# Where the preparation units stand in the cross-attention schedule of a two-layer decoder

## The chip, the cores and the metric

The kernel runs on one core of a Trainium2 chip. The time is the device time of one execution in microseconds; the median of three runs is given. The profile is of one execution.

## What is computed

Two decoder layers on x of shape (16, 256, 128), with a context of shape (16, 1601, 96) for each of the 16 batches:

```python
x = _layernorm(x + _L0_attn_ref(x, ...))           # self attention, 16 heads of 8
x = _layernorm(x + _L0_xattn_ref(x, ctx_768, ...)) # cross attention, 1601 keys
x = _layernorm(x + _L0_ffn_ref(x, ...))            # experts
x = _layernorm(x + _L1_attn_ref(x, ...))           # state space scan
x = _layernorm(x + _L1_xattn_ref(x, ctx_768, ...)) # cross attention, 1601 keys
x = _layernorm(x + _L1_ffn_ref(x, ...))            # feed forward
```

and in cross attention, for each batch:

```python
q = x @ w_q + b_q; k = context @ w_k + b_k; v = context @ w_v + b_v   # 16 heads of 8
weights = softmax(einsum('bqhd,bkhd->bhqk', q, k) / sqrt(8))
out = einsum('bhqk,bkhd->bqhd', weights, v) @ w_o + b_o
```

## The kernel before

`attention` (from L180 on) is one program for three stages: self attention, cross attention of layer 0 and cross attention of layer 1. x stays in SBUF for the whole kernel. Each engine walks the same list of units, made by `Attention._schedule` (L87) and cut into one list per batch by `plan`. Units synchronise by semaphores, and each engine does its share of a unit in the order of the list. A unit never overtakes another on its engine.

In cross attention a batch has 56 slots (`s`), 14 (`u`) for each of four groups of four heads (`g`). Slot t of one batch is iteration time t; an entry with a time below zero is done in an earlier iteration for a coming batch, one at 56 or above in a later one. Within a slot, units are sorted by rank: B, A, PV, MT, then all others, and among equals older batches first. The units:

- A (16 per group, so slots 2, 9, 16 and so on hold two): the products of queries with 401 keys for two heads, in bf16 parts (L506), of which VectorE takes the row maxima (L689) out of one of two banks of the PSUM `ring`.
- B (one per slot): the scores, transposed, with the maxima folded in, L540; two head units, each in one of three `sT` banks; ScalarE takes their exponential into `Pr` (L625). A B waits until the bank three units back is read, so until the first exponential of the slot before.
- PV (every odd slot): weights times V into `oT` (L559), for the exponentials of earlier slots. EV: ScalarE copies `oT` out at a group's end (L633).
- MT and ROWS: VectorE takes the minimum over blocks (L694), POOL splits it into three bf16 parts (L434 to L440), TensorE transposes them into the ring (L522, MT), ScalarE copies them to `mst` (L611), and SP sends them by DMA into `Q` (L397, ROWS). The first B of a group waits for that DMA (`max_rows`).
- Preparation of the next batch: XT (L465) transposes x, Q (L477) projects it, SPLIT_Q splits it on POOL into bf16 parts, STACK_Q is nine DMAs on SP; CT 0 to 2 (L473) transpose the context, K 0 to 2 (L484) project keys (VectorE copy L662), SPLIT_K on POOL (L313 to L319), STACK_K nine DMAs for each group, V 0 to 2 (L490) project values (VectorE copy L673).
- The end of a batch: OX (L569) transposes `oT` copies back for two groups, VectorE divides (L704, L706); ONT (L575) and OUT (L580, L582) project; VectorE adds x and takes statistics (L712 to L720), POOL the inverse root (L443, L445), VectorE normalises (LN, L725).

XT, Q, CT, K, V, A, OX, ONT, OUT and MT all pass through the two ring banks in turn: `slot_free` (L298) makes TensorE wait until the unit two before in the ring order has been read by its reader (`reader`: A, Q, K, V, OX, OUT by VectorE; XT, CT, MT, ONT by ScalarE).

`parts_of` (L284) puts batches 1 to 12 in a loop of two batches per round; the others are written out.

Before the change the even slots of a batch hold, behind B and A: 0 XT, 2 Q, 4 OX1 of the batch before, 6 CT0, 8 CT1, 10 MT1 and CT2, 12 K0, 14 K1, 16 K2, 18 ONT, 20 OUT, 22 V0, 24 MT2 and V1, 26 V2, 32 OX0, 38 MT3, 52 MT0. The odd slots hold B, A and PV.

Of the kernel before, what the change touches and what calls it, by code (L numbers as in the profile page):

```python
# [26 lines left out]
ROWS = P // 2  # L27
# [17 lines left out]
class Attention:  # L45
# [41 lines left out]
    def _schedule(self):  # L87
        s, u = self.slots, self.slots // QUADS
        out = []
        if self.cross:  # L90
            for g in range(QUADS):
                out += [(g * u - u - 5 + a * u // 16, ("A", g, a)) for a in range(16)]
                out += [(g * u - 4, ("MT", g)), (g * u - 2, ("ROWS", g))]
            out += [(-s, ("XT", 0)), (-s + 2, ("Q", 0)), (-s + 2, ("SPLIT_Q",))]
            out += [(-s + 6 + 2 * n, ("CT", n)) for n in range(3)]
            out += [(-s + 12 + 2 * n, ("K", n)) for n in range(3)]
            out += [(-s + 12 + 2 * self.split_of[j], ("SPLIT_K", j)) for j in range(len(self.ksplit))]
            out += [(-s + 22 + 2 * n, ("V", n)) for n in range(3)]
            out += [(-s + 8, ("STACK_Q",))]
            out += [(-s + at, ("STACK_K", g)) for g, at in enumerate((26, 30, 44, s + 1))]  # L100
            out += [(-2 * s + 27, ("LOAD_X",)), (-2 * s + 27, ("LOAD_C",))]
            end = 4
        else:
            for g in range(QUADS):
                out += [(g * u - s + a, ("A", g, a)) for a in range(2)]
                out += [(g * u - 5, ("MT", g)), (g * u - 5, ("ROWS", g))]
            out += [(-2 * s, ("XT", 0)), (-2 * s + 1, ("Q", 0)), (-2 * s + 1, ("SPLIT_Q",)), (-2 * s + 2, ("K", 0)),
                    (-2 * s + 2, ("SPLIT_K", 0)), (-2 * s + 4, ("V", 0)), (-3 * s + 4, ("LOAD_X",)),
                    (-2 * s + 3, ("STACK_Q",)), (-2 * s + 3, ("STACK_K", 0))]
            end = 2  # L110
        for g in range(QUADS):
            for cp in range(self.cps):
                for k in range(2):
                    out.append((g * u + 2 * cp + k, ("B", g, cp, k)))
                out.append((g * u + 2 * cp + 3, ("PV", g, cp)))
            out.append((g * u + u + 1, ("EV", g)))
        for half in range(2):
            out.append((2 * u * (half + 1) + end, ("OX", half)))
        out += [(s + (18 if self.cross else 4), ("ONT", 0)), (s + (20 if self.cross else 6), ("OUT", 0)),
                (s + (21 if self.cross else 7), ("LN",))]  # L120
        rank = {op: n for n, op in enumerate(("B", "A", "PV", "MT"))}
        return sorted(out, key=lambda e: (e[0], rank.get(e[1][0], 9)))

# [1606 lines left out]
```

## Time and profile before

| what | value |
|---|---|
| median of three runs | 4318.72 us (4313.16 to 4322.22) |
| the profiled execution | 4318.72 us |
| its span, first to last instruction | 4316.8 us |
| mean granted TensorE clock | 0.946 |
| busy TensorE / VectorE / ScalarE / POOL | 82% / 67% / 55% / 24% |

The span is what the profile's rows add up to. Busy shares are means over all stages: the two cross-attention stages fill some 1.6 ms each. A row of the timeline is a run of like instructions: its start, its duration, engine, source line, operands, count, and in brackets how long the engine was idle before it and what ended that.

### The profile page before, as it was taken

What the parts mean: (1) busy time and instruction counts of PE and PEld (TensorE: products, weight loads), DVE (VectorE), ACT (ScalarE), POOL (GpSimd) and SP (SyncE); (2) the same over time, 40 slices, a digit from 0 to 9 for tenths busy, and PEclk for the clock granted to TensorE, in tenths of its full rate; (3) what the DMA queues carried; (4) which work ended last, traced back from release to release, by engine and by line L of the source; (5) the groups of instructions that cost most, each with busy time, mean ns of one, the idle gap of its engine ahead of it and who ended that gap; (6) DMA issues with size and microseconds to landing.
All of it is one profiled execution on the core that took longest, in us unless ns stands there. A gap on an engine that the chain in (4) does not pass through costs nothing. (4 is left out here: it accounts for less than half of the span.)

```text
span 4316.8 us, 109832 instructions
## 1 busy us (share of the span) xinstructions
PE 3539.8 (82%) x39651; PEld 1868.4 (43%) x39651; DVE 2899.7 (67%) x3938; ACT 2369.1 (55%) x4687; POOL 1031.3 (24%) x1818
## 2 busy tenths in 40 slices
PE   4777588888888888887699583888888888888887
PEld 2444244343444444443466481444444444444435
DVE  4555777676777777774544696777777777677753
ACT  2445266666666656665233440666666666566663
POOL 3333322121222212121366002232121222221200
PEclk9899699999999999999799795999999999999998
DMA  2221222222222222221000002222322222223200
GB/s 74 53 62 43 62 59 63 55 53 56 55 53 50 49 58 65 58 49 26 1 0 0 1 0 56 55 49 52 71 50 58 53 56 54 50 49 70 49 16 25
DMA packets 222497, 200.15 MB, mean 46 GB/s; under 512 B 86918, under 2 KB 184444, under 8 KB 221964
## 3 DMA queue, kind: packets, MB, share of 16 engines
q1 hardware_dynamic: 221964, 193.04, 19.1%
q8 instruction: 335, 5.49, 0.5%
q14 instruction: 198, 1.62, 0.1%
HBM read 25.59 MB, written 2.10 MB: 6 GB/s over the span
## 5 line engine op out<-in xcount | busy, mean ns | idle before, releaser
L689 DVE TENSOR_REDUCE cross_nm<-cross_ring 128x2 f32<-128x802 f32 x2048 | 1992.6, 991 | 687.8 <-PE cross_ring L506 675.7
L625 ACT ACTIVATE cross_Pr<-cross_sT 128x512 f32<-128x512 f32 (+1 forms) x3584 | 1833.5, 563 | 1059.8 <-PE cross_sT L540 1058.7
L540 PE MATMUL cross_sT<-cross_Q,cross_K 64*128 64x256 bf16 x13312 | 1057.4, 276 | 243.5 <-ACT cross_Pr L625 206.2
L540 PEld LDWEIGHTS cross_sT<-cross_Q,cross_K 64*128 64x128 bf16 x13312 | 515.4, 96 | 937.6 <-ACT cross_Pr L625 789.6
L559 PE MATMUL cross_oT<-cross_Pr,cross_V 128*9 128x256 f32 x13312 | 902.7, 384 | 0.3 <-issue 0.3
L506 PE MATMUL cross_ring<-cross_K,cross_Q 64*128 64x401 bf16 x4096 | 672.2, 340 | 45.5 <-DVE cross_nm L689 17.6
L559 PEld LDWEIGHTS cross_oT<-cross_Pr,cross_V 128*9 128x9 f32 x13312 | 277.4, 90 | 386.6 <-issue 149.4
L434 POOL TENSOR_TENSOR cross_mp<-cross_nm,cross_one 128x8 bf16<-128x8 f32 x128 | 25.8, 202 | 1698.5 <-DVE cross_nm L694 1698.5
L506 PEld LDWEIGHTS cross_ring<-cross_K,cross_Q 64*128 64x128 bf16 x4096 | 201.1, 95 | 181.6 <-DVE cross_nm L689 101.8
L698 DVE TENSOR_REDUCE self_nm<-self_ring 128x4 f32<-128x1024 f32 x128 | 156.6, 1224 | 136.8 <-PE self_ring L513 136.8
L1241 DVE TENSOR_TENSOR moe_rc<-moe_r,moe_bank 128x512 f32<-128x512 f32 x128 | 87.8, 686 | 169.4 <-ACT moe_r L1132 169.4
L1013 POOL TENSOR_TENSOR moe_hh<-moe_r,moe_rc 128x512 f32<-128x512 f32 x128 | 162.4, 1270 | 156.0 <-DVE moe_rc L1241 155.3
L1132 ACT ACTIVATE moe_r<-moe_bank 128x512 f32<-128x512 f32 x144 | 86.0, 598 | 194.7 <-PE moe_bank L1071 193.5
L625 ACT ACTIVATE self_Pr<-self_sT 128x512 f32<-128x512 f32 x256 | 138.7, 594 | 96.8 <-PE self_sT L540 96.6
L1083 PEld LDWEIGHTS moe_bank<-moe_down,moe_hh 128*128 128x128 f32 x1152 | 150.6, 191 | 55.8 <-issue 47.4
L1382 PE MATMUL ssm_bank<-ssm_diag,ssm_state 128*128 x1024 | 125.1, 282 | 53.8 <-DVE ssm_state L1480 53.8
L313 POOL TENSOR_TENSOR cross_kparts<-cross_kf,cross_one 128x512 bf16<-128x512 f32 x120 | 102.3, 853 | 225.3 <-DVE cross_kf L662 216.7
L490 PE MATMUL cross_ring<-cross_wv,cross_cT 97*128 97x128 f32 (+1 forms) x832 | 122.4, 293 | 39.7 <-DVE cross_nm L689 26.3
L1083 PE MATMUL moe_bank<-moe_down,moe_hh 128*128 128x128 f32 x1152 | 152.6, 275 | 0.5 <-POOL moe_hh L1013 0.5
L1071 PE MATMUL moe_bank<-moe_xT,moe_up 128*128 (+1 forms) x288 | 147.5, 594 | 1.4 <-ACT moe_cT L1125 1.4
L1382 PEld LDWEIGHTS ssm_bank<-ssm_diag,ssm_state 128*128 128x128 f32 x1024 | 119.3, 195 | 59.6 <-issue 50.8
L1480 DVE TENSOR_TENSOR_SCAN ssm_state<-ssm_decay,ssm_dtu 128x2048 f32<-128x2048 f32 x32 | 139.2, 4404 | 4.4 <-PE ssm_bank L1382 2.3
(326 smaller groups left out, 3235.4 us busy)
## 6 DMA issues: line engine op xcount, KB each, us to landing
cross_K<-cross_kparts SPq DMA_DIRECT2D x1152, 100.1 KB, 2.3
cross_C<-in_ctx_dram SPq DMA_DIRECT2D x32, 576.0 KB
cross_Q<-cross_qparts SPq DMA_DIRECT2D x288, 64.0 KB, 2.1
self_Q<-self_qparts SPq DMA_DIRECT2D x144, 64.0 KB, 2.1
self_K<-self_kparts SPq DMA_DIRECT2D x144, 64.0 KB, 2.1
cross_xs<-X SPq DMA_DIRECT2D x32, 128.0 KB, 2.1
X<-in_x_dram SPq DMA_DIRECT2D x4, 512.0 KB, 6.0
self_xs<-X SPq DMA_DIRECT2D x16, 128.0 KB, 2.1
```

The costliest lines, as they stand in the source:

```text
L490: mm = pe.matmul(R[0:r, (c - lo) * D:(c - lo + 1) * D], cT[0:KD, s:s + r], wv[:, :], start=True, stop=True)
L506: mm = pe.matmul(R[:, 512 * j:512 * j + cfg.block], Q[ROWS * j:ROWS * (j + 1), pair, 0, t * P:(t + 1) * P], K[ROWS * j:ROWS * (j + 1), pai ...
L540: mm = pe.matmul(sT[0:r, cfg.sT_bank(rb, u + j), (c % 2) * S:(c % 2 + 1) * S], K[ROWS * j:ROWS * (j + 1), pair, t, s:s + r], Q[ROWS * j:RO ...
L559: mm = pe.matmul(oT[32 * j:32 * j + VR, 0:S], V[0:r, rb % VB, c, 4 * g + j, :], Pr[0:r, slot, (c % 2) * S:(c % 2 + 1) * S], start=(c == 0) ...
L625: act.activation(Pr[0:r, u % NPR, 0:nc_ * S], sT[0:r, cfg.sT_bank(rb, u), 0:nc_ * S], ACT.Exp).then_inc(exped, 1)
L689: dve.tensor_reduce(nm4[:, g % 2, t, :, pk, blk], R.rearrange("p (j n) -> p j n", j=2)[:, :, 0:cfg.block], AX.X, ALU.max, negate=True).the ...
L698: dve.tensor_reduce(nm[:, g % 2, :, :, a].rearrange("p t j -> p j t"), R.rearrange("p (j t n) -> p j t n", j=2, t=QT), AX.X, ALU.max, nega ...
L1013: pool.tensor_tensor(hh[:, q, :], r[:, q, :], rc[:, q, :], ALU.mult).then_inc(hidden, 1)
L1071: pe.matmul(bank[:, m % 2, :], up[:, m, :], xb, start=True, stop=True).then_inc(up_done, 1)
L1083: mm = pe.matmul(bank[:, 4, t * D:(t + 1) * D], hh[:, m % 3, t * P:(t + 1) * P], down[:, m, :], start=(m == 0 and t == 0), stop=(m == NCH ...
L1382: return pe.matmul(bank[:, tile // BT, (tile % BT) * D:(tile % BT + 1) * D], lhs, rhs, start=first and tile % BT == 0, stop=True, skip_gro ...
L1480: dve.tensor_tensor_scan(state[:, h, :], decay[:, h, :], dtu[:, h * HALF:(h + 1) * HALF], 0.0, ALU.mult, ALU.add).then_inc(scanned, 1)
```

## The change

It gives other times to the units of cross attention in the schedule. `end` (the delay of OX behind its second group) goes from 4 to 3, ONT, OUT and LN follow it at `s + end + 2`, `+ 4` and `+ 5`; for self attention, whose `end` is 2, these are s + 4, s + 6 and s + 7 as before. After the change a batch holds, behind B, A and PV if the slot has one: 1 CT0, 2 CT1, 3 OX1 of the batch before and CT2, 5 ONT and XT, 7 OUT and Q, 9 K0, 10 K1, 11 MT1 and K2, 25 MT2, 28 V0, 31 OX0 and V1, 34 V2, 39 MT3, 53 MT0. STACK_Q moves from slot 8 to 13; ROWS, STACK_K and the loads stay where they were. SPLIT_Q and SPLIT_K move with Q and K.

```diff
--- before.py
+++ after.py
@@ -90,16 +90,16 @@
         if self.cross:
             for g in range(QUADS):
                 out += [(g * u - u - 5 + a * u // 16, ("A", g, a)) for a in range(16)]
-                out += [(g * u - 4, ("MT", g)), (g * u - 2, ("ROWS", g))]
-            out += [(-s, ("XT", 0)), (-s + 2, ("Q", 0)), (-s + 2, ("SPLIT_Q",))]
-            out += [(-s + 6 + 2 * n, ("CT", n)) for n in range(3)]
-            out += [(-s + 12 + 2 * n, ("K", n)) for n in range(3)]
-            out += [(-s + 12 + 2 * self.split_of[j], ("SPLIT_K", j)) for j in range(len(self.ksplit))]
-            out += [(-s + 22 + 2 * n, ("V", n)) for n in range(3)]
-            out += [(-s + 8, ("STACK_Q",))]
+                out += [(g * u - 3, ("MT", g)), (g * u - 2, ("ROWS", g))]
+            out += [(-s + 1 + n, ("CT", n)) for n in range(3)]
+            out += [(-s + 5, ("XT", 0)), (-s + 7, ("Q", 0)), (-s + 7, ("SPLIT_Q",))]
+            out += [(-s + 9 + n, ("K", n)) for n in range(3)]
+            out += [(-s + 9 + self.split_of[j], ("SPLIT_K", j)) for j in range(len(self.ksplit))]
+            out += [(-s + 28 + 3 * n, ("V", n)) for n in range(3)]
+            out += [(-s + 13, ("STACK_Q",))]
             out += [(-s + at, ("STACK_K", g)) for g, at in enumerate((26, 30, 44, s + 1))]
             out += [(-2 * s + 27, ("LOAD_X",)), (-2 * s + 27, ("LOAD_C",))]
-            end = 4
+            end = 3
         else:
             for g in range(QUADS):
                 out += [(g * u - s + a, ("A", g, a)) for a in range(2)]
@@ -116,8 +116,7 @@
             out.append((g * u + u + 1, ("EV", g)))
         for half in range(2):
             out.append((2 * u * (half + 1) + end, ("OX", half)))
-        out += [(s + (18 if self.cross else 4), ("ONT", 0)), (s + (20 if self.cross else 6), ("OUT", 0)),
-                (s + (21 if self.cross else 7), ("LN",))]
+        out += [(s + end + 2, ("ONT", 0)), (s + end + 4, ("OUT", 0)), (s + end + 5, ("LN",))]
         rank = {op: n for n, op in enumerate(("B", "A", "PV", "MT"))}
         return sorted(out, key=lambda e: (e[0], rank.get(e[1][0], 9)))
```

## Rows read from the trace of the kernel before

**Rows 1.** The page: busy us (share) of the engines; the group of L689 (mean ns).

```profile
PE 3539.8 (82%) x39651; PEld 1868.4 (43%) x39651; DVE 2899.7 (67%) x3938; ACT 2369.1 (55%) x4687; POOL 1031.3 (24%) x1818
...
L689 DVE TENSOR_REDUCE cross_nm<-cross_ring 128x2 f32<-128x802 f32 x2048 | 1992.6, 991 | 687.8 <-PE cross_ring L506 675.7
```

**Rows 2.** Timeline of TensorE, plain slots: start us, duration us, instructions, [idle before].

```profile
847.94 0.61 PE L540 MATMUL cross_sT<-cross_Q,cross_K 64*128 64x256 bf16 x8
...
849.32 0.61 PE L540 MATMUL cross_sT<-cross_Q,cross_K 64*128 64x256 bf16 x8 [0.59 <-ACT cross_Pr L625]
...
850.03 1.05 PE L559 MATMUL cross_oT<-cross_Pr,cross_V 128*9 128x256 f32 x16
851.01 0.61 PE L540 MATMUL cross_sT<-cross_Q,cross_K 64*128 64x256 bf16 x8
...
852.39 0.61 PE L540 MATMUL cross_sT<-cross_Q,cross_K 64*128 64x256 bf16 x8 [0.59 <-ACT cross_Pr L625]
```

**Rows 3.** Timeline of ScalarE, the same stretch.

```profile
848.67 1.08 ACT L625 ACTIVATE cross_Pr<-cross_sT 128x512 f32<-128x512 f32 x2 [0.75 <-PE cross_sT L540]
```

**Rows 4.** Windows of one batch, and after a loop gap: us, busy (instructions), clock.

```profile
1269.68:1321.37 51.69, 46.96 (x555) 23.54 (x551) 38.14 (x53) 31.35 (x65) 19.26 (x30) 1.00 0.18 42
1321.37:1363.00 41.63, 35.24 (x492) 16.01 (x488) 32.04 (x37) 29.62 (x60) 1.62 (x8) 1.00 0.33 75
782.55:793.77 11.22, 10.25 (x70) 3.72 (x71) 5.36 (x6) 5.00 (x10) 1.95 (x4) 0.56 0.24 56
```

**Rows 5.** Timeline of TensorE: CT, K1 and OUT in their even slots.

```profile
800.93 0.64 PE L473 MATMUL cross_ring<-ident_f,cross_C 128*96 128x128 f32 x4
...
812.06 1.13 PE L484 MATMUL cross_ring<-cross_cT,cross_wk 97*128 97x512 f32 x2
813.12 0.61 PE L540 MATMUL cross_sT<-cross_Q,cross_K 64*128 64x256 bf16 x8
...
823.05 0.49 PE L580 MATMUL cross_ring<-cross_wo,cross_OnT 128*128 128x128 f32 x2
...
824.72 0.61 PE L540 MATMUL cross_sT<-cross_Q,cross_K 64*128 64x256 bf16 x8
```

**Rows 6.** Timeline of TensorE: extras that waited for a ring bank.

```profile
805.97 0.70 PE L473 MATMUL cross_ring<-ident_f,cross_C 128*96 128x128 f32 x5 [0.84 <-DVE cross_nm L689]
...
816.29 1.29 PE L484 MATMUL cross_ring<-cross_cT,cross_wk 97*128 97x512 f32 x4 [0.92 <-DVE cross_nm L689]
...
829.79 0.34 PE L506 MATMUL cross_ring<-cross_K,cross_Q 64*128 64x401 bf16 x2 [0.57 <-DVE cross_V L673]
...
832.92 1.16 PE L490 MATMUL cross_ring<-cross_wv,cross_cT 97*128 97x128 f32 x8 [0.88 <-DVE cross_nm L689]
...
1274.26 0.70 PE L477 MATMUL cross_ring<-cross_xT,cross_wq 128*128 128x256 f32 x2 [0.91 <-DVE cross_nm L689]
```

**Rows 7.** Timeline of VectorE: the y add of OUT, and LN.

```profile
824.94 0.42 DVE L712 TENSOR_TENSOR cross_y<-cross_ring,X 128x256 f32<-128x256 f32 x1 [0.78 <-PE cross_ring L582]
...
827.31 0.60 DVE L725 TENSOR_SCALAR X<-cross_y,cross_mv,cross_rstd 128x128 f32 x2 [0.21 <-POOL cross_rstd L445]
```

**Rows 8.** The tile qparts: count, duration ns min/median/max.

```profile
L313 POOL TENSOR_TENSOR cross_qparts<-cross_qf,cross_one x30: 612/612/614, 507.7 to 4031.4; 128x256 bf16<-128x256 f32 x30
```

**Rows 9.** Timeline of TensorE: slot 38 with MT3, to the B it serves.

```profile
854.25 0.61 PE L540 MATMUL cross_sT<-cross_Q,cross_K 64*128 64x256 bf16 x8
...
855.33 0.28 PE L522 MATMUL cross_ring<-ident_b,cross_mp 128*32 128x128 bf16 x2 [0.30 <-DVE cross_nm L689]
855.63 0.61 PE L540 MATMUL cross_sT<-cross_Q,cross_K 64*128 64x256 bf16 x8
...
859.86 0.61 PE L540 MATMUL cross_sT<-cross_Q,cross_K 64*128 64x256 bf16 x8
```

**Rows 10.** The tile mst: ScalarE copy (ns) and DMA landing (us).

```profile
L611 ACT ACTIVATE cross_mst<-cross_ring x128: 361/361/372, 498.3 to 4176.6; 32x256 bf16<-32x256 bf16 x128
...
DMA to landing us min/median/max: 1.7/1.8/3.8
```

## Prediction

> **What bounds the kernel now.** First the shares on the page: TensorE is busy 82% of the span and nothing else is above 67%, so the question is what TensorE does and waits for [rows 1]. The chain that ended last lies wholly in the feed-forward stage, and the change touches only cross attention, so that view is no help. The timeline of TensorE inside one batch is.
>
> Read it slot by slot, from one L540 group (B, the scores) to the next. An even slot holds B and A (L506, the row maxima) and lasts 1.38 us (847.94 to 849.32). An odd slot also holds PV (L559): it starts 0.71 into its slot (850.03) and the next B follows its end, 1.69 in all (849.32 to 851.01), with no wait behind it [rows 2]. So B and A occupy 0.71 us, and an even slot has 1.37 - 0.71 = 0.66 us to spare. That length is a chain and not work: 0.73 after B starts, ScalarE begins the first exponential (848.67), which takes 0.54 (half of the 1.08 for two), and 0.1 later a score bank is free for the next B [rows 3]. The row shows this as 0.59 idle until ACT cross_Pr [rows 2]. I call the other units (XT, Q, CT, K, V, OX, ONT, OUT, MT) extras: up to 0.66 us of them is hidden in an even slot, none behind a PV.
>
> The windows of one batch show what the extras cost today: slots 0 to 27 take 51.69 us, slots 28 to 55 take 41.63 us, both at full clock, 93.3 us together [rows 4]. The second half holds only OX0 and two MT; I take 0.25 off for them, which leaves 41.4 for a plain half. So extras cost (51.69 - 41.4) + 0.25 = 10.5 us a batch. Some of that is work beyond 0.66: K1 makes its slot 0.71 + 1.06 = 1.77, OUT 0.71 + 1.67 = 2.38 [rows 5]. The rest are waits for the two ring banks that VectorE empties: 0.84 before CT2, 0.92 before K2, 0.57 before an A behind V0, 0.88 before V1, 0.91 before Q [rows 6].
>
> **The change, part by part.** It adds and removes no instruction. All 19 extras stand in even slots before (17 of the 28). After, four do: CT1 (slot 2), K1 (10), V0 (28), V2 (34). Fifteen come behind PV: CT0 (1), OX1 and CT2 (3), ONT and XT (5), OUT and Q (7), K0 (9), MT1 and K2 (11), MT2 (25), OX0 and V1 (31), MT3 (39), MT0 (53).
>
> What one costs behind PV is its whole stretch, from its start to the next B. K: 1.06 (812.06 to 813.12, busy 1.13). OUT: 1.67 (823.05 to 824.72) [rows 5]. The others are their busy time less 0.06: K2 1.23, V 1.10, Q 0.64, CT2 0.64 [rows 6], CT 0.58 [rows 5], MT 0.22 [rows 9]. OX I take as CT's four transposes, 0.58, and XT and ONT, with two, as 0.38. The ten odd slots add 0.58 + 1.22 + 0.76 + 2.31 + 1.06 + 1.45 + 0.22 + 1.68 + 0.22 + 0.22 = 9.7 us.
>
> In even slots only the excess counts, 0.71 + stretch - 1.37: K1 0.40, V0 0.44, V2 (ten matmuls, so some 1.35) 0.69. Together 1.5.
>
> Waits, by walking the two banks with VectorE's 0.99 us for the read of one A [rows 1]:
> - Slot 2 holds two A, then CT1, which needs the bank of the first, as Q did there with a wait of 0.91 [rows 6]. The second A also waits for ScalarE's copy of CT0, about 0.2. I take 1.1 over plain.
> - Slots 7 to 9. VectorE has the y add and statistics of OUT, Q's read, A1.15's read and LN queued ahead of A2.0. The y add starts 1.89 after OUT does, and LN ends 2.97 after the y add starts, one A read included [rows 5, 7]. With two short PE slots ahead of it K0 waits for A2.0's bank, about 0.6, and A2.1 0.5 before it: 1.1.
> - K1 behind the copy of K0 and V1 behind A3.10: 0.1 each.
>
> After: 9.7 + 1.5 + 2.4 = 13.6 us, against 10.5: **+3.1 us a batch**. The change does take the waits of [rows 6] away, 4.1 us, but it gives up the cover in 13 even slots, and waits return in slots 2 and 9.
>
> Queues that units are moved past. POOL now splits Q (four operations of 0.61 us and a little more, some 2.8 us with their gaps) just ahead of the split of group 1's maxima [rows 8]; by my walk that ends some 2.5 us before MT1, so it costs nothing, and without this cover MT1 and all behind it on TensorE would be late. The splits of K start about 3 slots earlier on POOL and are over before A2.15. SP issues ROWS1 before the nine query copies and not after them: these are wanted at slot 37, so nothing. VectorE's copies delay the A reads behind them, counted above. ScalarE reads CT, ONT, XT behind both exponentials of its slot, when it is idle anyway.
>
> MT one slot later is the delicate step. In slot 39 it would start at 1.70; transposes 0.28, ScalarE 0.36, two handovers of 0.04, landing 1.8 [rows 9, 10]: 4.22 after the slot began. The B that waits for max_rows comes 859.86 - 855.63 = 4.23 after that start now, and 4.23 to 4.45 with MT's 0.22 in the slot. It is covered by 0.01 to 0.23 us, so nothing; if it were not, B and both engines behind it stand. The Trainium skill, DMA: Bandwidth & Descriptors (Anatomy of one DMA), has a fixed cost of about 2.0 us per DMA; by that, as an estimate, B would wait up to 0.2 us three times a batch, some 17 us in all, and the median of 1.8 here stands against it.
>
> The stages. Each has 14 full batches, 14 x 3.1 = 43; its first batch has no OUT (about +0.4), its last only OX, ONT, OUT (about +1.8). At the start VectorE reads K0 only when its own split of Q is done, so having CT ahead costs next to nothing there, and MT0 comes one A read later (0.9). Together 46.5, twice 93 us. In self attention the last three times come out as before. The pause at the end of a loop body and the lower clock behind it (0.56 granted over 11.22 us, so mostly 1.2 GHz) stay; both versions are bound by work there [rows 4]. The profiled execution is itself the median, 4318.72 (its span is 4316.8), so 4318.7 + 93 = **4412 us**.
>
> Bounds, with d the change per batch and the sum 28 d + 6. From below: no wait of the 2.4 arises, d = +0.7, 4345; if each of the ten odd slots is also 0.1 cheaper, d = -0.3, 4316, no change. From above: waits twice as long, d = +5.5, 4479. I take the middle, as the walk uses the read time that made today's waits of 0.84 to 0.92.
>
> **Rivals.**
> - R1, faster. The even slot behind a lengthened odd slot gets shorter: its 0.59 idle is a debt that ScalarE works off, not a chain. Then an odd slot costs only what exceeds 0.66: 5.2 us fall out, d = 13.6 - 5.2 - 10.5 = -2.1, and the time is 4266 us. It decides if B to B in even slots falls under 1.2. Against it: behind a slot of 1.86 (852.39 to 854.25) the even one is still 1.38 (854.25 to 855.63) [rows 2, 9].
> - R2, cheap extras. PV's 1.0 us gives VectorE time to free every bank: no waits, d = +0.7, 4345 us. Against it, slots 2 and 9 hold two A each. The Trainium skill, TensorE: Matmul & The Clock Gate (on the engine's queue), says weight loads are pulled ahead of matmuls in flight. By it the first load behind each PV would be hidden, an estimate of 0.1 in ten slots, and the time some 28 us lower. In the row, no B behind a PV starts before its end.
> - R3, late maxima. The ROWS transfer lands after B wants it, 0.5 to 1 us in three groups: 4412 + 45 to 90, 4457 us or more. For it: a cover of 0.01 to 0.23 us and a longest landing of 3.8. Against it: the median of 1.8 [rows 10].
> - R4, no change. The removed waits balance the lost cover; only the lower bound has it, 4316 us.
>
> **How the numbers follow.** The forecast as summed 0.58, R3 0.12, R2 0.17, R1 0.08, R4 0.05. A measurement of this kernel tells some 0.2% (9 us) from nothing. Slower is forecast, R2 and R3: 0.87; same 0.05; faster 0.08. The range goes from R2, a little below for shared errors, to R3's near end: 4340 to 4460. It leaves out R1, R4 and R3's far end.
>
> **What would show it.** At full clock a batch of about 96.4 us, not 93.3. Slots 4, 6, 8, 14, 16, 18 at 1.37 with 0.59 idle until ACT cross_Pr before the next B; slot 5 near 2.45, slot 7 near 4.0, slot 11 near 3.1. Idle until DVE cross_nm before Q, V and CT2 gone, before CT1 and K0 there. No wait of B for the DMA of mst. The prediction is wrong if plain even slots are shorter than 1.37 (R1), if slots 2 and 9 have no waits (R2), or if B waits at slots 0, 28 or 42 (R3).

## The result, and the profile after the change

| | before | after |
|---|---|---|
| median (range), us | 4316.43 (4313.16 to 4322.22), 4 runs | 4388.59 (4383.13 to 4393.00), 4 runs |
| profiled execution, its span, us | 4318.72, 4316.8 | 4394.22, 4392.3 |
| mean granted TensorE clock of the profiled execution | 0.946 | 0.943 |

The ratio is 1.0165, with a 95% interval of 1.0147 to 1.0182 (before has one run more here than in its own table): the kernel became slower by 72 us (63 to 79), where +93 was forecast. The lines of the new kernel.py are one lower: B is L539, A L505, PV L558, the read of the maxima L688, the exponential L624.

The page, first its line of engines and then its group of the scores B (busy us, mean ns, idle before and its releaser); the reader compares with [rows 1]:

```profile
PE 3506.8 (80%) x39651; PEld 1890.5 (43%) x39651; DVE 2908.9 (66%) x3938; ACT 2404.4 (55%) x4687; POOL 1029.5 (23%) x1818
...
L539 PE MATMUL cross_sT<-cross_Q,cross_K 64*128 64x256 bf16 x13312 | 1058.1, 276 | 441.1 <-ACT cross_Pr L624 402.6
```

The instructions are the same in kind and number, but TensorE's share falls from 82% to 80%. B now stands 402.6 us behind the exponentials. In the trace of before that was half as much:

```profile
PE cross_sT L540 <- ACT cross_Pr L625: 206.2, 435, 0.7
```

The waits of TensorE after the change name what else changed (engine, its tile and line, whom it waited for: total us, times, longest):

```profile
PE cross_sT L539 <- ACT cross_Pr L624: 402.6, 776, 0.7
...
PE cross_ring L472 <- DVE cross_nm L688: 23.2, 30, 0.9
PE cross_ring L483 <- DVE cross_nm L688: 21.4, 28, 0.8
...
PE cross_sT L539 <- DMA cross_Q<-cross_mst: 7.0, 14, 1.0
...
PE cross_ring L483 <- DVE cross_kf L661: 5.2, 25, 1.3
```

The four waits of [rows 6] on VectorE's read were 24 to 28 us each in the whole of before (CT2, K2, V1, Q). Two of that size are left (CT1 at L472, K0 at L483), and V and Q no longer wait for it. In their place are 341 more waits of B for an exponential, and a small one that was not there before: B for the transfer of the maxima, 7.0 us in 14 times.

The windows of one batch at full clock, its slots 0 to 27 and, of the batch before it, 28 to 55, beside [rows 4] (window, length, busy us and instructions of TensorE, its weight loads, VectorE, ScalarE and POOL, granted clock, DMA share, GB/s):

```profile
3313.38:3364.59 51.21, 42.90 (x527) 20.67 (x524) 36.44 (x49) 32.19 (x65) 19.19 (x30) 1.00 0.13 32
3269.11:3313.38 44.27, 37.93 (x518) 19.26 (x515) 33.97 (x41) 29.94 (x60) 1.62 (x8) 1.00 0.36 82
```

Together 95.5 us against 93.3, all at the full granted clock (1.00), so the clock has no part in this difference. The first half is no shorter, though all three V and an OX have left it; the second half pays for them, 44.27 against 41.63. Windows over the two cross-attention stages give 1623.60 and 1605.30 us against 1589.10 and 1571.00: +34.5 and +34.3, so 68.8 of the 75.5 us between the two spans. The stage of self attention ahead of them, which did not change, gives the other 6.7 (443.60 against 436.90 us up to its end); its length differs between executions (below).

Now TensorE's timeline, by which the forecast can be held against the slots. First slots 2 to 9 of one batch (start us, duration us, instructions, idle before):

```profile
3316.59 0.61 PE L539 MATMUL cross_sT<-cross_Q,cross_K 64*128 64x256 bf16 x8
...
3318.47 0.64 PE L472 MATMUL cross_ring<-ident_f,cross_C 128*96 128x128 f32 x4 [0.78 <-DVE cross_nm L688]
3319.04 0.61 PE L539 MATMUL cross_sT<-cross_Q,cross_K 64*128 64x256 bf16 x8
...
3321.82 0.61 PE L539 MATMUL cross_sT<-cross_Q,cross_K 64*128 64x256 bf16 x8
...
3323.19 0.61 PE L539 MATMUL cross_sT<-cross_Q,cross_K 64*128 64x256 bf16 x8 [0.59 <-ACT cross_Pr L624]
...
3325.51 0.61 PE L539 MATMUL cross_sT<-cross_Q,cross_K 64*128 64x256 bf16 x8
...
3326.89 0.61 PE L539 MATMUL cross_sT<-cross_Q,cross_K 64*128 64x256 bf16 x8 [0.59 <-ACT cross_Pr L624]
...
3328.58 0.49 PE L579 MATMUL cross_ring<-cross_wo,cross_OnT 128*128 128x128 f32 x2
...
3330.87 0.61 PE L539 MATMUL cross_sT<-cross_Q,cross_K 64*128 64x256 bf16 x8
...
3332.25 0.61 PE L539 MATMUL cross_sT<-cross_Q,cross_K 64*128 64x256 bf16 x8 [0.59 <-ACT cross_Pr L624]
...
3335.18 1.13 PE L483 MATMUL cross_ring<-cross_cT,cross_wk 97*128 97x512 f32 x2 [0.77 <-DVE cross_nm L688]
3336.24 0.61 PE L539 MATMUL cross_sT<-cross_Q,cross_K 64*128 64x256 bf16 x8
```

From one B to the next: slot 2 takes 2.45 (CT1 waits 0.78), slot 3 2.78, slot 4 1.37 with 0.59 idle, slot 5 2.32, slot 6 1.38, slot 7 3.98, slot 8 1.38, slot 9 3.99 (K0 waits 0.77). Slot 8 follows 3.98 us of a lengthened slot, and it is no shorter for that.

VectorE's timeline shows why K0 waits:

```profile
3331.68 0.46 DVE L665 TENSOR_SCALAR cross_qf<-cross_ring,cross_bq 128x256 f32<-128x256 f32 x1
3332.05 0.98 DVE L688 TENSOR_REDUCE cross_nm<-cross_ring 128x2 f32<-128x802 f32 x1
3333.07 0.19 DVE L693 TENSOR_REDUCE cross_nm<-cross_nm 128x8 f32<-128x32 f32 x1
3333.17 1.05 DVE L724 TENSOR_SCALAR X<-cross_y,cross_mv,cross_rstd 128x128 f32 x2
3334.15 1.88 DVE L688 TENSOR_REDUCE cross_nm<-cross_ring 128x2 f32<-128x802 f32 x2
```

Q's read, the last read of a group and LN stand ahead of A2.0's read, which begins at 3334.15 and ends near 3335.1; K0 begins at 3335.18. TensorE had begun A2.0 and A2.1 at 3332.69. VectorE served its units in the order of their issue, whatever was wanted most; the Trainium skill, TensorE: Matmul & The Clock Gate (engine queue depths, in the part on the array's architecture), calls VectorE's queue a strict first-in-first-out, and these rows agree.

### The profile page after: what moved, and what is told of

Its sections match the earlier page's. It is cut to its first block and busy times, and to the rows that moved or that the text cites. A ratio compares the mean times of both kernels' runs of the same rounds, so it can differ in the third digit from the quotient of the medians.

```text
span 4392.3 us, 109834 instructions
## 1 busy us (share of the span) xinstructions
PE 3506.8 (80%) x39651; PEld 1890.5 (43%) x39651; DVE 2908.9 (66%) x3938; ACT 2404.4 (55%) x4687; POOL 1029.5 (23%) x1818
## 5 line engine op out<-in xcount | busy, mean ns | idle before, releaser
L688 DVE TENSOR_REDUCE cross_nm<-cross_ring 128x2 f32<-128x802 f32 x2048 | 1983.9, 992 | 674.7 <-PE cross_ring L505 670.5
L624 ACT ACTIVATE cross_Pr<-cross_sT 128x512 f32<-128x512 f32 (+1 forms) x3584 | 1833.4, 563 | 992.4 <-PE cross_sT L539 989.2
L539 PE MATMUL cross_sT<-cross_Q,cross_K 64*128 64x256 bf16 x13312 | 1058.1, 276 | 441.1 <-ACT cross_Pr L624 402.6
L539 PEld LDWEIGHTS cross_sT<-cross_Q,cross_K 64*128 64x128 bf16 x13312 | 516.0, 96 | 1099.4 <-ACT cross_Pr L624 930.9
L558 PE MATMUL cross_oT<-cross_Pr,cross_V 128*9 128x256 f32 x13312 | 899.0, 383 | 0.0
L505 PE MATMUL cross_ring<-cross_K,cross_Q 64*128 64x401 bf16 x4096 | 668.7, 340 | 26.9 <-DVE cross_nm L688 16.5
L558 PEld LDWEIGHTS cross_oT<-cross_Pr,cross_V 128*9 128x9 f32 x13312 | 278.2, 90 | 403.1 <-ACT cross_Pr L624 147.4
L505 PEld LDWEIGHTS cross_ring<-cross_K,cross_Q 64*128 64x128 bf16 x4096 | 202.1, 95 | 117.3 <-DVE cross_nm L688 62.1
L624 ACT ACTIVATE self_Pr<-self_sT 128x512 f32<-128x512 f32 x256 | 138.8, 594 | 97.7 <-PE self_sT L539 97.5
L605 ACT ACTIVATE cross_cT<-cross_ring 96x512 f32<-96x512 f32 (+1 forms) x96 | 58.6, 611 | 161.4 <-PE cross_ring L472 161.4
## 6 DMA issues: line engine op xcount, KB each, us to landing
cross_K<-cross_kparts SPq DMA_DIRECT2D x1152, 100.1 KB, 2.3
```

Source lines behind the costliest of these rows:

```text
L505: mm = pe.matmul(R[:, 512 * j:512 * j + cfg.block], Q[ROWS * j:ROWS * (j + 1), pair, 0, t * P:(t + 1) * P], K[ROWS * j:ROWS * (j + 1), pai ...
L539: mm = pe.matmul(sT[0:r, cfg.sT_bank(rb, u + j), (c % 2) * S:(c % 2 + 1) * S], K[ROWS * j:ROWS * (j + 1), pair, t, s:s + r], Q[ROWS * j:RO ...
L558: mm = pe.matmul(oT[32 * j:32 * j + VR, 0:S], V[0:r, rb % VB, c, 4 * g + j, :], Pr[0:r, slot, (c % 2) * S:(c % 2 + 1) * S], start=(c == 0) ...
L624: act.activation(Pr[0:r, u % NPR, 0:nc_ * S], sT[0:r, cfg.sT_bank(rb, u), 0:nc_ * S], ACT.Exp).then_inc(exped, 1)
L688: dve.tensor_reduce(nm4[:, g % 2, t, :, pk, blk], R.rearrange("p (j n) -> p j n", j=2)[:, :, 0:cfg.block], AX.X, ALU.max, negate=True).the ...
```

## The experiments

Ten kernels were run, each beside runs of the kernel before on the same chip; its median there lay between 4317.13 and 4322.10 us. The differences in us are worked out from the ratios. "Batch" is from one XT to the next at full clock (93.3 us in before, 95.5 to 96.0 in after).

### Is the even slot a chain or a debt? pad_odd and pad_even

Both take the kernel before and issue A's two matmuls four times over in four plain slots of a batch, into the same bank with the same values: the same extra work, once in odd slots (behind which PV stands) and once in even ones.

```diff
-                            for j in range(2):
+                            # pad_odd: slots 45, 47, 49, 53
+                            for j in (0, 1) * (4 if ix in ((0, 10), (0, 12), (0, 14), (1, 3)) else 1):
+                            # pad_even: slots 42, 46, 48, 50
+                            for j in (0, 1) * (4 if ix in ((0, 6), (0, 11), (0, 13), (0, 15)) else 1):
```

> The same padding in four plain odd slots (a = 10, 12, 14 of group 0 and a = 3 of group 1, slots 45, 47, 49, 53), ahead of PV. Theory: all of it is paid, 0.5 x 4 x 32 = +64 us, 4381 us, and the even slots behind them are still 1.37. Rival (the idle of the even slot is a debt): the even slot behind each gets 0.5 shorter, and the time is that of the kernel before.

> The kernel before with four A units of each batch (a = 6, 11, 13, 15 of group 0, in the plain even slots 42, 46, 48, 50) whose pair of matmuls is issued four times instead of once, with the same result. Each adds three pairs, 3 x 0.17 = 0.5 us of TensorE work, less than the 0.66 of room. Theory (room in even slots): within 0.2% of the kernel before, those slots stay at 1.37 and their idle until the exponentials falls from 0.59 to about 0.1. Rival (TensorE's total work decides): +0.5 x 4 x 32 = +64 us, 4381 us.

pad_odd: 4382.14 us (4376.62 to 4395.35), ratio 1.0147 (1.0125 to 1.0169), so some +63. pad_even: 4341.10 us (4339.46 to 4344.96), ratio 1.0051 (1.0034 to 1.0068), so some +22. TensorE's timeline of pad_odd, an odd slot and the even one behind it:

```profile
1358.89 1.05 PE L559 MATMUL cross_oT<-cross_Pr,cross_V 128*9 128x256 f32 x16
1359.87 0.61 PE L540 MATMUL cross_sT<-cross_Q,cross_K 64*128 64x256 bf16 x8
...
1361.24 0.50 PE L540 MATMUL cross_sT<-cross_Q,cross_K 64*128 64x256 bf16 x6 [0.59 <-ACT cross_Pr L625]
```

The padded slot, from 1357.60, takes 2.27 (1.76 without the pad), and the next even one 1.37 with its whole 0.59 of idle: nothing is paid back. Four slots longer by 0.51 are 2.0 us a batch, 57 us in 28; the pauses at the loop ends add 3. R1 is refuted: the gap that the odd slot leaves is not worked off in the even one. The same in pad_even, slots 50 and 51:

```profile
1353.87 0.61 PE L540 MATMUL cross_sT<-cross_Q,cross_K 64*128 64x256 bf16 x8
1354.32 0.84 PE L506 MATMUL cross_ring<-cross_K,cross_Q 64*128 64x401 bf16 x8
1355.24 0.61 PE L540 MATMUL cross_sT<-cross_Q,cross_K 64*128 64x256 bf16 x8
1355.69 0.33 PE L506 MATMUL cross_ring<-cross_K,cross_Q 64*128 64x401 bf16 x2
1356.25 0.34 PE L506 MATMUL cross_ring<-cross_K,cross_Q 64*128 64x401 bf16 x2 [0.23 <-DVE cross_nm L689]
```

The padded even slot is still 1.37 long: 0.51 us of work in it is free on TensorE. But the expectation of "same" failed. The pad makes A's bank ready later, VectorE's read of it ends later, and in slot 51, where two A stand, the second waits 0.23 and the slot takes 2.27 and not 1.87: 0.40 a batch, 11 us. The pauses are worth 3 more (35.3 against 32.2 us of "issue" ahead of B). Of the other 8, some 3 lie outside the two cross-attention stages: the profiled executions differ by 21.1 us in span and by 18.1 in these stages (1574.0 and 1579.9 us from the first to the last matmul, against 1568.8 and 1567.0). The rest was not found.

### One part alone: mt_only and prep_only

mt_only is the kernel before with only the MT moved; prep_only is the changed kernel with the MT where they were.

```diff
-                out += [(g * u - 4, ("MT", g)), (g * u - 2, ("ROWS", g))]
+                out += [(g * u - 3, ("MT", g)), (g * u - 2, ("ROWS", g))]
```

> The kernel before with one edit: the four MT units one slot later, behind PV. Theory (an even slot hides up to 0.66 us, and what it holds beyond that or must wait for a ring bank is paid): slots 10 and 24 lose the ring wait that MT caused in front of CT2 (0.84) and V1 (0.88), and the 0.2 of MT itself, and MT costs 0.09 behind each PV: 2.51 to 1.37, 2.96 to 1.80, d = -2.1 us a batch, 28 x 2.1 = -59, so about 4257 us. Rival (late maxima: ROWS lands too late when MT moves): B waits 0.5 to 1 us in three groups, d near 0 or above, 4316 us or more.

> The changed kernel with the MT units put back into the even slots; so the change without its MT part. Theory: MT1 in slot 10 takes a ring bank ahead of K1, which then waits for the read of A2.2, some 0.9 us; the other three MT are hidden again or cost the same 0.09. d about +0.8 over the changed kernel, 4389 + 22 = 4411 us. Rival (ROWS one slot later is what costs in the changed kernel): the time falls by up to 0.5 us in three groups, to 4345 to 4380 us.

mt_only: 4268.67 us (4261.69 to 4271.47), ratio 0.9889 (0.9866 to 0.9912), so -48. Slot 10 of its batch:

```profile
1273.56 0.61 PE L540 MATMUL cross_sT<-cross_Q,cross_K 64*128 64x256 bf16 x8
1274.01 0.33 PE L506 MATMUL cross_ring<-cross_K,cross_Q 64*128 64x401 bf16 x2
1274.27 0.70 PE L473 MATMUL cross_ring<-ident_f,cross_C 128*96 128x128 f32 x5
1275.21 0.61 PE L540 MATMUL cross_sT<-cross_Q,cross_K 64*128 64x256 bf16 x8 [0.24 <-ACT cross_Pr L625]
```

CT2 no longer waits [rows 6]: slot 10 takes 1.65 and not 2.51, and slot 24 with V1 1.81 and not 2.97. The MT there had taken a ring bank for itself, and the extra behind it had to wait for the other. That is 2.0 us of gain a batch. Behind PV an MT costs 0.09, but MT3 and MT0 had cost that before too, in the slot behind them (1.78 and not 1.70), so only MT1 and MT2 are paid anew. The expected 4257 was missed by 12 us, and one wait that it left out is of that size:

```profile
1328.89 0.61 PE L540 MATMUL cross_sT<-cross_Q,cross_K 64*128 64x256 bf16 x8 [0.70 <-DMA cross_Q<-cross_mst]
```

It comes to 9.2 us in 15 times. It need not be the whole cause of the miss: in the profiled executions the two cross-attention stages together are 57 us shorter than before, as much as the 59 expected, and the rest of the kernel, whose code is the same, is 6 us longer.

prep_only: 4403.86 us (4394.59 to 4406.19), ratio 1.0199 (1.0175 to 1.0223). No B waits for that transfer, as before. The batch takes 96.3 us, at most 0.8 more than in the changed kernel; the intervals of the two ratios overlap by a little, so there the move of the MT is worth 0 to some 30 us, 15 by the ratios themselves. The same edit that gains 48 us in the old schedule gains less in the new one, because two extras had to wait behind an MT in the old one (CT2 in slot 10, V1 in slot 24) and only K1 in slot 10 does so here:

```profile
3345.08 1.13 PE L483 MATMUL cross_ring<-cross_cT,cross_wk 97*128 97x512 f32 x2 [0.57 <-DVE cross_nm L688]
```

Slot 10 takes 2.93 with MT1 and K1, and 2.01 in the changed kernel; slot 11 takes 2.91 and there 3.09. That is 0.74 us a batch, 21 us in 28, of which the late maxima take 7.0 back: 14, and 15 were measured. All of the loss lies in the other moves, 120 us from mt_only to after.

### One extra behind PV: out_odd; two of them back: ct_even

out_odd is the kernel before with ONT, OUT and LN one slot later each (19, 21, 22). ct_even is the changed kernel with CT1 and CT2 in the plain even slots 4 and 6.

```diff
-        out += [(s + (18 if self.cross else 4), ("ONT", 0)), (s + (20 if self.cross else 6), ("OUT", 0)),
-                (s + (21 if self.cross else 7), ("LN",))]
+        out += [(s + (19 if self.cross else 4), ("ONT", 0)), (s + (21 if self.cross else 6), ("OUT", 0)),
+                (s + (22 if self.cross else 7), ("LN",))]
...
-            out += [(-s + 1 + n, ("CT", n)) for n in range(3)]
+            out += [(-s + at, ("CT", n)) for n, at in enumerate((1, 4, 6))]
```

> The kernel before with ONT moved from slot 18 to 19, OUT from 20 to 21 and LN from 21 to 22, so both come behind a PV. No new ring wait is expected. Theory (the room of 0.66 us in an even slot is lost for each unit that leaves it): ONT +0.3 to 0.4, OUT 1.67 - 1.0 = +0.6, together +0.95 us a batch, 28 x 0.95 = +27, 4343 us; slots 18 and 20 are 1.37 with 0.59 idle until the exponentials. Rival (the idle of the even slot is a debt that the longer odd slot pays): within 5 us of the kernel before, and the even slots behind them shorter than 1.37.

> The changed kernel with CT1 in slot 4 instead of 2 and CT2 in slot 6 instead of 3. Theory: slot 2 loses the ring wait of CT1 and its work, 2.45 to 1.37; slot 3 loses CT2, 2.78 to about 2.25; slots 4 and 6 stay at 1.37: d = -1.6 us a batch, 28 x 1.6 = -45, 4344 us. Rival (the place of a unit does not matter, only its work): only the wait of slot 2 is saved, about 0.7, 4369 us.

out_odd: 4356.31 us (4353.38 to 4359.94), ratio 1.0094 (1.0075 to 1.0113), so +41, and +25 was expected. TensorE's timeline of slot 21 and of an A in slot 23:

```profile
1317.48 0.61 PE L540 MATMUL cross_sT<-cross_Q,cross_K 64*128 64x256 bf16 x8 [0.59 <-ACT cross_Pr L625]
...
1320.84 0.61 PE L540 MATMUL cross_sT<-cross_Q,cross_K 64*128 64x256 bf16 x8
...
1324.74 0.34 PE L506 MATMUL cross_ring<-cross_K,cross_Q 64*128 64x401 bf16 x2 [1.12 <-DVE cross_V L673]
```

Slot 21 with OUT takes 3.36 against 1.70, and the even slot 20, rid of it, 1.38 against 2.37: OUT costs 1.66 behind PV and 1.0 in an even slot, the 0.66 of room to the digit. What the expectation missed is slot 23: OUT's y add, its statistics and LN run a slot later on VectorE, and as they stand in its queue ahead of V0's copy, that copy ends later. The A behind it waits 1.12 and not 0.57 [rows 6]. In all 28 such waits grew from 15.6 to 31.3 us, which is the missing 16.

ct_even: 4344.55 us (4339.87 to 4346.11), ratio 1.0053 (1.0036 to 1.0069), so +23, and +28 was expected. CT1's wait in slot 2 and the cost of CT2 behind PV are gone, and two thirds of the slowdown with them, 48 of 72 us; the batch takes 94.1 to 94.7.

### A schedule by the rule: spread, spread2, spread3, spread4

If extras are free up to 0.66 us in a plain even slot, and dear behind PV, they belong one to an even slot, each away from slots with two A. All four keep MT behind PV but spread2, which gives the MT even slots of their own and moves CT into the end of the batch before. Slots of each kernel:

```
          CT        XT  Q   K         V         OX0 OX1 ONT OUT LN
spread    0 4 6     8   10  14 18 20  28 34 38  32  12  22  24  25
spread4   0 4 6     8   10  14 18 20  28 34 46  32  12  22  24  25
spread3   0 4 6     8   10  14 18 20  28 42 46  34  22  26  32  33
spread2   46 48 54  0   4   6 8 14    28 34 42  32  18  20  22  23
```

As an example the core of spread against the changed kernel (SPLIT_K moves with K):

```diff
-            out += [(-s + 1 + n, ("CT", n)) for n in range(3)]
-            out += [(-s + 5, ("XT", 0)), (-s + 7, ("Q", 0)), (-s + 7, ("SPLIT_Q",))]
-            out += [(-s + 9 + n, ("K", n)) for n in range(3)]
...
-            out += [(-s + 28 + 3 * n, ("V", n)) for n in range(3)]
-            out += [(-s + 13, ("STACK_Q",))]
+            out += [(-s + at, ("CT", n)) for n, at in enumerate((0, 4, 6))]
+            out += [(-s + 8, ("XT", 0)), (-s + 10, ("Q", 0)), (-s + 10, ("SPLIT_Q",))]
+            out += [(-s + at, ("K", n)) for n, at in enumerate((14, 18, 20))]
...
+            out += [(-s + at, ("V", n)) for n, at in enumerate((28, 34, 38))]
+            out += [(-s + 15, ("STACK_Q",))]
```

> The changed kernel with MT behind PV as it has it, and all other units in even slots, one to a slot, none in a slot with two A: CT 0, 4, 6, XT 8, Q 10, OX1 12, K 14, 18, 20, ONT 22, OUT 24, V 28, 34, 38, OX0 32. Theory: only excess over the 0.66 is paid, K 0.4 + 0.4 + 0.6, V 0.4 + 0.4 + 0.65, OUT 1.0, OX1 0.1, MT 0.36, some 0.5 of waits: 4.9 us a batch instead of 10.5 before and 12.8 in the changed kernel, d = -5.6, 4316 - 155 = about 4160 us. Rival (what counts is the total of TensorE work and not its slots): no faster than the kernel before by more than the ring waits of 4.1 us that it also avoids, 28 x 4.1 = 115, 4200 us or above. Rival (debt): 4316 - 115 too, since place would not matter.

> As spread, but MT back in slots 10, 24, 38, 52 with nothing else in them, so that ROWS is never late, and the next batch's CT already in slots 46, 48, 54 of the batch before it: XT 0, Q 4, K 6, 8, 14, OX1 18, ONT 20, OUT 22, V 28, 34, 42, OX0 32. Theory: K 0.4 + 0.4 + 0.6, V 0.4 + 0.4 + 0.65, OUT 1.0, CT2 in a short slot 0.2, some 1 us of small waits and of 1.76 instead of 1.69 behind full even slots: 5.1 us a batch over plain against 6.5 in spread and 10.5 before, 28 x -5.4 = -151, 4166 us. Rival (what spread gained came from moving MT): slower than spread, 4190 us or more.

> The schedule of the kernel spread with its losses moved: one extra in one even slot, none behind the rows of P times V. CT 0, 4, 6; XT 8; Q 10; K 14, 18, 20; STACK_Q at 15; OX1 22; ONT 26; V 28, 42, 46; OUT 32, LN at 33; OX0 34; MT stay behind PV. Theory (an extra in a plain even slot is paid only above the room of some 0.66 us): against spread it saves the ones-times-reciprocal product that stood in a short slot (0.5 us), the wait of 0.55 us of V2, some 0.2 us at the slot with two A units behind OUT and 0.25 us at slot 26, so 1.5 us in a batch; 28 x 1.5 = 42 us under spread's 4190, about 4148 us, batches near 87.8 us. Rival (what spread lost comes back elsewhere, at the ring of three or at VectorE's queue): 4190 us or more, batches of 89 us and over, with new waits on VectorE's copies in the rows of TensorE.

> The kernel spread with one unit moved: V2 goes from slot 38 to slot 46. In spread, V2 waited 0.55 us there for the bank that VectorE still had to read (the slot took 2.66 us); in the kernel spread3, V2 at slot 46 made a slot of 2.02 us with no wait. Nothing else moves. Theory (a wait costs what it is long, and goes if the unit stands where its bank is free): 0.64 us less in a batch, 28 x 0.64 = 18 us, so 4172 us against spread's 4190, ratio 0.967. Rival (V2 at slot 46 loads the last slots of a batch ahead of the pause at the end of the loop body, or delays an A read as in pad_even): what is gained at slot 38 comes back, 4185 us or more.

| kernel | us, median (range) | ratio to before (95%) | expected us |
|---|---|---|---|
| spread | 4189.80 (4188.93 to 4191.38) | 0.9709 (0.9688 to 0.9730) | 4160 |
| spread2 | 4211.89 (4208.81 to 4219.29) | 0.9754 (0.9738 to 0.9771) | 4166 |
| spread3 | 4224.60 (4221.10 to 4225.86) | 0.9781 (0.9764 to 0.9799) | 4148 |
| spread4 | 4185.40 (4183.87 to 4191.06) | 0.9687 (0.9674 to 0.9701) | 4172 |

All four beat both kernels, the best by 3.1% of before, so the rule holds as far as these schedules go. Spread is also faster than the 4200 us of its rivals, though only by 10 us; it is pad_odd and out_odd that decide against them. Each of the four fell short of its number. In spread OX1 stands in slot 12, a short one (its B has half the work): with the slot behind it that takes 2.93 us and not 2.45, where 0.1 was expected, and 0.38 in 28 batches is 11 of the 30 us missed. Most else that was found are waits for VectorE or POOL. V2 waited 0.55 in one batch of spread, and that became the 18 us expected of spread4. The sum of this wait in spread and in spread4 says otherwise:

```profile
PE cross_ring L489 <- DVE cross_nm L688: 8.1, 26, 0.6
```

```profile
PE cross_sT L539 <- DMA cross_Q<-cross_mst: 7.8, 15, 0.9
...
PE cross_ring L489 <- DVE cross_nm L688: 0.8, 2, 0.4
```

The wait was 0.31 us on average, so its removal was worth 7.3 us, and 3.0 of that came back in the late maxima (4.8 us in spread). The spans differ by 5.9 us. The rival, 4185 us or more, was right about the time (4185.40) and in part about the cause; the intervals of the two ratios overlap, so that spread4 is the faster one is not shown. A wait is priced by its total over the run, not by one case times 28.

spread3 was to mend spread and lost 31 us to it. Its waits:

```profile
PE cross_ring L505 <- DVE cross_nm L688: 36.0, 90, 0.8
...
PE cross_ring L521 <- POOL cross_mp L439: 15.2, 30, 1.3
...
PE cross_ring L505 <- DVE cross_On L705: 11.1, 30, 0.4
```

In spread the first is 20.6 us in 58 times, the second 2.8 in 3, and the third is not there. OX1 at 22 puts its reciprocal and product on VectorE just ahead of the reads of slot 23's two A. OX0 behind LN does the same to slot 35. And POOL is at the splits of K until 730.4, so the maxima's split is late and MT2 waits 0.41 at 731.51; in spread the long slot of OUT had stood in between. These three make +39, V2's wait -6.6: the rival that was written down with it held.

spread2 has the batch of spread at full clock (89.2 us). From the third XT to the fifteenth of a stage it takes 92.3 and 92.2 us a batch, and spread 91.7 and 91.5. Its MT in even slots wait for a ring bank again (35.8 us in 80 times). In slots 38 and 52 such a wait of 0.3 is covered, as the slot still takes 1.38; in slot 24 it is not, since VectorE has OUT's statistics to do first:

```profile
3322.59 0.28 PE L521 MATMUL cross_ring<-ident_b,cross_mp 128*32 128x128 bf16 x2 [0.63 <-DVE cross_nm L688]
```

Slots 24 and 25 take 1.67 and 2.38 there, where they are 1.37 and 1.70 when plain. B, with XT at L464, stands 48.6 us at "issue" against 31.1 in spread; why more of its loop went to such pauses was not settled. The rival, slower than spread and 4190 us or more, held for the time. It did not for the cause that it gave, the move of the MT: with them in even slots spread2 is still some 106 us faster than before.

## Why the prediction was right, and where its numbers were off

- **The mechanism** held: even slots 4, 6, 8 and 14 to 24 take 1.37 or 1.38, with 0.59 idle behind ACT cross_Pr before the next B, as forecast (0.42 behind slot 16, whose second A fills some of it), and pad_odd and out_odd show the 0.66 of room by itself.
- **The extras in even slots**, 1.5 forecast: K1 0.47 (0.40), V0 0.43 (0.44), V2 0.65 (0.69) beyond 1.37, together 1.55.
- **The waits**, 2.4 forecast: slot 2 1.08 (1.1), slots 7 to 9 1.06 (1.1), K1 0.16 (0.1), V1 nothing (0.1), together 2.3. R2's absence of waits is refuted in both places that it named.
- **The extras behind PV** were the term that was mis-sized: 9.7 forecast, 8.9 measured. OUT with Q (2.28 against 2.31), K0 (1.06), MT1 with K2 (1.40 against 1.45) and OX0 with V1 (1.63 against 1.68) came nearly as summed. The short transposes did not: an MT costs 0.09 and not 0.22 (1.78 or 1.79 against 1.70), ONT with XT 0.62 and not 0.76, OX1 with CT2 1.08 and not 1.22, CT0 0.53 and not 0.58. The MT starts 0.87 after its PV does where a B starts 0.98 after it, so a part of it lies beside PV's end, as these rows show:

```profile
3265.55 1.05 PE L558 MATMUL cross_oT<-cross_Pr,cross_V 128*9 128x256 f32 x16
3266.42 0.28 PE L521 MATMUL cross_ring<-ident_b,cross_mp 128*32 128x128 bf16 x2
3266.62 0.41 PE L539 MATMUL cross_sT<-cross_Q,cross_K 64*65 64x256 bf16 x4
```

- **A reading that was wrong**: against R2 the prediction says that no B behind a PV starts before its end. In its own [rows 2] the PV of 850.03 lasts 1.05, to 851.08, and the B starts at 851.01, 0.07 before that (the ends of matmul rows are modelled). The rows above have the same for the MT, by 0.18. Nothing in the sum hung on it, as the slots were measured from B to B, but R2 had more for it than was said.
- The rule in the Trainium skill, TensorE: Matmul & The Clock Gate (on the engine's queue), of weight loads pulled ahead would by the prediction's estimate have taken 1.0 us a batch off, 0.1 at each of the ten places. The rows give 0.8, and most of it at the short units, 0.05 or less at each place with a long one. So they agree with it for the short ones at most, and no run here separates it from other overlap of two matmul groups.
- **The batch**: 8.9 + 1.55 + 2.3 = 12.7 us over plain against 10.5, d = +2.2 and not +3.1. 28 times 2.2 is 61, and with the late maxima's 7.0 it is 68 of the 68.8 us in the two stages. That leaves hardly anything of the 6 us that the sum had for the first and last batches.
- **The late maxima (R3)** were costed at nothing and cost 7.0 us: this step failed, in a small way. A B that waits at slot 0, 28 or 42 was the prediction's own sign that it is wrong, and the sign came, at a tenth of R3's price. The cover was worked out with the median landing of 1.8, at slot 39. Here is one at slot 28:

```profile
1248.01 0.28 PE L521 MATMUL cross_ring<-ident_b,cross_mp 128*32 128x128 bf16 x2
...
1251.18 0.61 PE L539 MATMUL cross_sT<-cross_Q,cross_K 64*128 64x256 bf16 x8 [0.46 <-DMA cross_Q<-cross_mst]
```

  Its transfer of 16 KB took 2.3 us from issue to landing, with three transfers of K's parts (100.1 KB each) issued right behind it. So B waits only when a landing is well above the median, and not three times a batch: of the 14 waits 12, 5.2 us in all, stand behind landings of 2.0 to 2.8 us. The other two, 0.9 each, are in the first batches of the stages, with the common landing of 1.8. Seven of the 12 are at slot 28, where the transfers of K's parts follow: one in each of the six rounds of the loop in the first cross-attention stage, always in the same one of its two batches, and one in the second stage. Four are at slot 42 and one at slot 0. Why one batch of a round waits and the other does not was not settled. R3's price of 45 to 90 us was far too high for the same reason.
- **POOL**: the split of group 1's maxima ended at 3336.58 in the batch above and MT1 began at 3339.82, 3.2 us later (2.5 forecast): covered. spread3 shows what it costs when such a split is late, 15.2 us of waits.
- **Self attention** was forecast unchanged; its 6.7 us are no effect of the edit. TensorE's first instruction of cross attention comes at 454.3 us in before, 461.0 in after, and between 452.1 and 458.2 in the ten experiments, with the same code ahead of it. Without this the profiled execution would stand at +69.

## What to carry to other kernels

Where two engines hand a buffer back and forth in a fixed chain, the bound engine has slots with room and slots without: read the length and the idle of each kind from the timeline, and put fill-in work one piece to a slot with room. A long piece in a full slot costs its whole length, and the slot after it pays nothing back. Then walk the queue of the engine that empties the buffers, since here most of what the schedules fell short by, where it was found, lay in VectorE's or POOL's order. Price a wait by its total in the view of waits, and only where its slot got longer, for a wait inside the room of a slot costs nothing; and price a transfer by its slow tail when the cover is thin.

## What was not expected of the hardware

- The pause at the end of the loop body was longer with a few matmuls more in the body, but only in the first of the two stages. Ahead of B it is 32.2 us in 10 times in before, and 35.3 and 35.4 in pad_even and pad_odd, which add 24 matmuls to a batch. In the first stage the five pauses are 2.7 to 3.4 us in before and 3.75 to 4.0 in both others; in the second they are 2.8 to 3.5 in all three. The cause was not sought.
- The same transfer of 16 KB lands in 1.7 to 2.8 us in one execution, with a median of 1.8. The fixed cost of about 2.0 us in the Trainium skill, DMA: Bandwidth & Descriptors (Anatomy of one DMA), which is fitted to transfers that GpSimd issues where these are SyncE's, lies between this median and the longest. An even 2.0 for every transfer would not give some groups a wait and others none, as is seen here.
